# A graph kernel's adjacency matrices: turned by VectorE in 32x32 blocks after a strip load, in place of TensorE transposes

## The diff under test

The adjacency of a group is loaded by four transfers, one for each 32 partitions. Partition b of strip s receives, from each row 32k+b, the 32 columns from 32s on and the 32 from 128+32s on, 128 bytes each, so that the 32x32 blocks already stand in their turned places. VectorE then turns each block within itself, one instruction a graph, from `adj_sb` to a new tile `adjT`. The TensorE transposes and their four turns in the PSUM rotation are gone, and the edge product reads `adjT` in SBUF. The turning stands in VectorE's order ahead of `nodes_lo` (in group 0: ahead of the first edge product), and the load of a group waits for the turning of the group before.

```diff
--- before.py
+++ after.py
@@ -40,16 +40,15 @@
 KDIST = 4 * ROWS
 
 
-(T0, T1, M0, M1, M2, C0, C1, SR, D0, D1, D2, D3, J0, J1, J2, J3, N0, N1) = range(18)
-J = (J0, J1, J2, J3)
+(T0, T1, M0, M1, M2, C0, C1, SR, D0, D1, D2, D3, N0, N1) = range(14)
 D = (D0, D1, D2, D3)
-FRONT = 18
-
-
-BANK = {T0: 0, T1: 1, M0: 2, M1: 0, M2: 1, C0: 2, C1: 0, SR: 1, D0: 2, D1: 0, D2: 1, J0: 2, J1: 0, J2: 1,
-        J3: 2, N0: 0, N1: 1}
-BEFORE = {M1: T0, M2: T1, C0: M0, C1: M1, SR: M2, D0: C0, D1: C1, D2: SR, J0: D0, J1: D1, J2: D2, J3: J0,
-          N0: J1, N1: J2, T0: N0, T1: N1, M0: J3}
+FRONT = 14
+SQ = 32
+
+
+BANK = {T0: 0, T1: 1, M0: 2, M1: 0, M2: 1, C0: 2, C1: 0, SR: 1, D0: 2, D1: 0, D2: 1, N0: 0, N1: 1}
+BEFORE = {M1: T0, M2: T1, C0: M0, C1: M1, SR: M2, D0: C0, D1: C1, D2: SR, N0: D1, N1: D2, T0: N0, T1: N1,
+          M0: D0}
 
 (CV_BB, CV_B, CV_AB, CV_A, CV_CB, CV_C) = range(6)
 CONV = 6
@@ -124,7 +123,8 @@
         xc_lo = sb("xc_lo", [P, tiles * P], F32R)
         nm_hi = sb("nm_hi", [P, tiles * P], F32R)
         nm_lo = sb("nm_lo", [P, tiles * P], F32R)
-        adj_sb = sb("adj_sb", [P, GB, 2, nodes])
+        adj_sb = sb("adj_sb", [P, 2, GB, nodes])
+        adjT = sb("adjT", [P, GB, 2, nodes])
         edge = sb("edge", [P, GB, 2, nodes])
         msg = sb("msg", [P, tiles, MS])
         stage = sb("stage", [P, 2, 2, GB, SLOT])
@@ -178,7 +178,8 @@
 
 
         x_in = [sem(f"x_in{i}") for i in range(2)]
-        adj_in = [sem(f"adj_in{b}") for b in range(GB)]
+        adj_in = sem("adj_in")
+        adj_turned = sem("adj_turned")
         out_stored = [sem(f"out_stored{h}") for h in range(2)]
 
         front_done = sem("front_done")
@@ -351,17 +352,18 @@
 
             x_groups = x.rearrange("(g b) (t p) c -> g p b t c", b=GB, p=P)
             o_groups = out.rearrange("(g b) (t p) c -> g p b t c", b=GB, p=P)
-            a_graphs = adj.rearrange("(g b) (t p) m -> g b p t m", b=GB, p=P)
+            a_strips = adj.rearrange("g n m -> (g n) m").rearrange(
+                "(g k b) (t s a) -> g s b t k a", k=GB * nodes // SQ, b=SQ, s=P // SQ, a=SQ)
 
             def step(it, par, front, back, load):
                 g = 2 * it + par
                 first = isinstance(it, int) and g == 0
                 second = isinstance(it, int) and g == 1
                 if front:
-                    for b in range(GB):
-
-                        wait(sp, front_done, FRONT * (g - 1) + J[b] + 1)
-                        sp.dma_start(adj_sb[:, b, :, :], a_graphs[g, b]).then_inc(adj_in[b], 16)
+                    wait(sp, adj_turned, GB * g)
+                    for s in range(P // SQ):
+                        sp.dma_start(adj_sb[s * SQ:(s + 1) * SQ].rearrange("b t g (j a) -> b t (g j) a", a=SQ),
+                                     a_strips[g, s]).then_inc(adj_in, 16)
                 if first:
                     load_x(0, 1, 1)
                 if back and not second:
@@ -847,11 +849,19 @@
                                            v[:, :, src * ROWS:(src + 1) * ROWS])
                 last.then_inc(stage_ready, 1)
 
+            def turn_adjacency(g):
+
+                wait(dve, edge_ready, GB * g)
+                dve.wait_ge(adj_in, 16 * (P // SQ) * (g + 1))
+                for b in range(GB):
+                    dve.transpose(adjT[:, b], adj_sb[:, :, b, :]).then_inc(adj_turned, 1)
+
             def edge_weights(g, b):
                 dve.wait_ge(exp_ready, GB * g + b + 1)
-                dve.wait_ge(front_done, FRONT * g + J[b] + 1)
+                dve.wait_ge(adj_turned, GB * g + b + 1)
                 v = edge[:, b].rearrange("p t n -> p (t n)")
-                dve.tensor_tensor(v, fbk[BANK[J[b]]][:], v, ALU.mult).then_inc(edge_ready, 1)
+                dve.tensor_tensor(v, adjT[:, b].rearrange("p t n -> p (t n)"), v, ALU.mult)\
+                   .then_inc(edge_ready, 1)
 
             def leaves_lo(g, n):
                 wait(dve, conv_done, CONV * g)
@@ -931,6 +941,8 @@
                     gathered_lo(0)
                 elif back:
                     finish(slot_two_before(it, par), gb - 1, 1)
+                if front and not first:
+                    turn_adjacency(g)
                 if front:
                     nodes_lo(par, g, 0)
                     nodes_lo(par, g, 1)
@@ -946,6 +958,7 @@
 
                     halve_state()
                     sum_taps()
+                    turn_adjacency(0)
                     edge_weights(0, 0)
                     edge_weights(0, 1)
                     filters_lo(B)
@@ -1045,7 +1058,6 @@
                      C1: (h1_ready, 4, 4), SR: (rows_ready, 1, 1), N0: (nm_lo_ready, 2, 1),
                      N1: (nm_lo_ready, 2, 2)}
             for b in range(GB):
-                freed[J[b]] = (edge_ready, GB, b + 1)
                 freed[D[b]] = (exp_ready, GB, b + 1)
 
             def front_bank(use, g):
@@ -1115,16 +1127,6 @@
                                          start=True, stop=True)
                         if mt == 1:
                             last.then_inc(front_done, 1)
-
-            def turn_adjacency(g, b):
-
-                bank = front_bank(J[b], g)
-                pe.wait_ge(adj_in[b], 16 * (g + 1))
-                for mt in range(2):
-                    for nt in range(2):
-                        last = pe.transpose(bank[:, mt * nodes + nt * P:mt * nodes + (nt + 1) * P],
-                                            adj_sb[:, b, nt, mt * P:(mt + 1) * P], ident[:])
-                last.then_inc(front_done, 1)
 
             def gather(g, h):
 
@@ -1258,9 +1260,6 @@
                     gate_end(Z0, 2, 0)
                     gate_end(IN0, 0, 0)
                 if front:
-                    turn_adjacency(g, 0)
-                    turn_adjacency(g, 1)
-                    turn_adjacency(g, 2)
                     pe.wait_ge(exp_ready, GB * g + GB)
                 if back:
                     gate_state(1 - par, gb, 1)
@@ -1268,9 +1267,6 @@
                     gate_start(1 - par, R1, 1, 1)
                     xc_is_ready(gb, 1)
                     gate_end(R1, 1, 1)
-                if front:
-                    turn_adjacency(g, 3)
-                if back:
                     pe.wait_ge(rz_ready, 4 * gb + 1)
                     gate_start(1 - par, Z1, 2, 1)
                     gate_end(Z1, 2, 1)
```

## What the kernel has to compute

```python
h = relu(layernorm(x))                       # (32, 256, 128)
xc = transpose(h, (0, 2, 1))
c = bn2(conv17(relu(bn1(conv1(xc)))))        # 17 taps over the nodes
x_conv = transpose(relu(c + xc), (0, 2, 1))
s = h @ w_se.T + b_se                        # (.., 256, 3)
dist = sq[:, :, None] + sq[:, None, :] - 2 * einsum('bnd,bmd->bnm', s, s)
A = exp(-dist) * adj                         # adj: (32, 256, 256) of 0 and 1
msg = relu(h @ w_msg.T + b_msg)
x_nmp = einsum('bnm,bmd->bnd', A, msg)
# GRU cell: gates r, z, n from [x_conv, x_nmp] and from h
return x + (1 - z) * n + z * h
```

## Where the time went without the edit

| what | value |
|---|---|
| median of three runs | 354.23 us |
| the profiled execution | 353.83 us, its span 351.8 us |
| granted TensorE clock, mean | 0.982 |
| TensorE busy | 320.8 us (91%) |
| VectorE busy | 256.6 us (73%) |
| ScalarE busy | 154.9 us (44%) |
| GpSimd busy | 117.6 us (33%) |
| DMA, mean over the span | 54 GB/s |
| chain that ended last | PE 68%, DVE 16%, issue 6%, ACT 4% |

### One profiled run, no edit

How to read it: one execution, slowest core, us unless ns; L and a number is a source line. 1 busy time by engine, 2 the same in 40 slices (tenths; PEclk the granted TensorE clock), 3 DMA queues, 4 the chain that set the end, 5 groups by cost and what they waited for, 6 DMA issues and landing times.

```text
span 351.8 us, 6309 instructions
## 1 busy us (share of the span) xinstructions
PE 320.8 (91%) x2077; PEld 286.3 (81%) x2077; DVE 256.6 (73%) x552; ACT 154.9 (44%) x289; POOL 117.6 (33%) x92
## 2 busy tenths in 40 slices
PE   0475599999999999999999999999999999999992
PEld 0374599789987799789988899889988999789981
DVE  2669995798479866898379857898489847484344
ACT  1245714662355504752356505742457325560240
POOL 2209035620536033710635051710644052603200
PEclk9998699999999999999999999999999999999998
DMA  6733101040402122040303021031103020002002
GB/s 209 216 91 85 37 10 51 1 121 1 121 0 92 32 61 61 2 119 30 90 0 95 25 61 58 5 114 31 30 0 119 0 60 0 1 0 61 0 0 60
DMA packets 29031, 18.90 MB, mean 54 GB/s; under 512 B 3155, under 2 KB 28886, under 8 KB 28886
## 3 DMA queue, kind: packets, MB, share of 16 engines
q1 hardware_dynamic: 27718, 18.62, 17.9%
q10 hardware_dynamic: 1296, 0.07, 0.3%
HBM read 14.49 MB, written 4.19 MB: 53 GB/s over the span
## 4 chain that ended last, share of the span: by engine, by line
PE 68%; DVE 16%; issue 6%; ACT 4%; DMA 2%; ACTq 2%; DVEq 1%
PE conv_bank L1007 41%; PE gate_bank L1007 9%; PE front_bank L1094 5%; PE front_bank L1136 4%; PE front_bank L1007 2%; DMA bn<-in_L_gnn_bn_m 2%; DVE edge L854 2%; PE gate_bank L1174 2%; PE front_bank L1125 2%; ACT leaf_hi L571 2%; DVE scratch L885 2%; PE front_bank L1077 2%; DVE leaf_lo L686 1%; DVE stats L758 1%; DVE scratch L882 1%
## 5 line engine op out<-in xcount | busy, mean ns | idle before, releaser
L1007 PE MATMUL conv_bank<-leaf_hi,filt_hi 128*128 128x256 f32 x320 | 95.0, 297 | 5.2 <-DVE leaf_lo L686 4.2
L1007 PE MATMUL conv_bank<-leaf_lo,filt_hi 128*128 128x256 f32 x320 | 91.9, 287 | 0.0
L1007 PE MATMUL conv_bank<-leaf_hi,filt_lo 128*128 128x256 f32 x320 | 91.7, 287 | 0.0
L1007 PEld LDWEIGHTS conv_bank<-leaf_hi,filt_hi 128*128 128x128 f32 x320 | 61.2, 191 | 8.1 <-issue 6.4
L453 POOL TENSOR_TENSOR scratch<-hT,scratch 128x512 f32<-128x512 f32 x16 | 24.5, 1560 | 117.3 <-DVE scratch L797 117.3
L1007 PEld LDWEIGHTS conv_bank<-leaf_lo,filt_hi 128*128 128x128 f32 x320 | 61.1, 191 | 0.0
L1007 PEld LDWEIGHTS conv_bank<-leaf_hi,filt_lo 128*128 128x128 f32 x320 | 61.0, 190 | 0.0
L788 DVE SCALAR_TENSOR_TENSOR hT_lo<-front_bank,hT_hi 128x512 fp32r<-128x512 f32 x16 | 11.0, 690 | 35.4 <-ACT hT_hi L607 35.4
L537 ACT ACTIVATE scratch<-scratch,ih_bias 128x512 f32<-128x512 f32 x16 | 11.6, 725 | 42.1 <-DVE scratch L885 42.1
L1136 PE MATMUL front_bank<-edge,msg 128*128 128x256 f32 x128 | 28.9, 379 | 0.0
L468 POOL TENSOR_TENSOR sect<-Xe,sect 128x544 f32<-128x544 f32 x8 | 10.9, 1356 | 51.2 <-ACT sect L634 51.2
(11 more groups left out here) (157 smaller groups left out, 784.4 us busy)
## 6 DMA issues: line engine op xcount, KB each, us to landing
adj_sb<-in_adj SPq DMA_DIRECT2D x32, 256.0 KB, 2.9
x_ring<-in_x SPq DMA_DIRECT2D x8, 512.0 KB, 3.9
out<-x_ring SPq DMA_DIRECT2D x16, 256.0 KB, 2.3
scratch<-in_L_gnn_conv_w SPq DMA_DIRECT2D x1, 1088.0 KB, 7.4
edge<-in_L_gnn_w_ih SPq DMA_DIRECT2D x1, 384.0 KB, 7.8
edge<-in_L_gnn_w_hh SPq DMA_DIRECT2D x1, 192.0 KB, 5.7
edge<-in_L_gnn_conv_w ACTq DMA_DIRECT2D x1, 64.0 KB, 3.3
edge<-in_L_gnn_w_msg SPq DMA_DIRECT2D x1, 64.0 KB
```

The lines of the kernel that those rows point to most:

```text
L1007: last = pe.matmul(out_ap, lhs, rhs, start=start and n == 0, stop=stop and n == len(terms) - 1)
```

## Timing with the edit

Run time went up by 0.77%.

The changed kernel took 357.27 us (357.20 to 357.52, four runs), the kernel before 354.24 us beside it: a ratio of 1.0077, 95% interval 1.006 to 1.0094. That is 3.0 us, or 0.8%, slower. The profiled execution took 357.52 us, its span 355.7 us, against 353.83 and 351.8 us: these two executions lie 3.7 us apart, the medians 3.0.

What follows compares the result with a forecast made beforehand. VectorE and TensorE were taken to bound the kernel in turn, VectorE ending each step. 354.2 + 2.8 (group 0) - 2 (group 7) = 355.0; with some GpSimd contention 355.3 us, range 352.3 to 361.

Steps and rivals of the forecast that it cites:

- VectorE's transposes in groups 1 to 7: Four 128x512 transposes a group, 2.8 us, ahead of line 788 in VectorE's 4.98 us gap: claimed free.
- TensorE's transposes in groups 1 to 6: Removing 2.2 us a group in the step's second half: taken as 0, since VectorE's line 885 still ends the step.
- Group 0: VectorE's transposes stand ahead of the edge products at 32.82, where TensorE waits for VectorE: 2.8 us paid.
- Group 7: No further group's statistics are computed; VectorE had waited 4.49 us for the transposes: about 2 us come back.
- The loads: 8,192 pieces of 128 B a group at 36 ns take 18.6 us, claimed to fit in a 39 us step.

## Looking back

### Why the forecast of a slight loss was right, and what it missed

The kernel was forecast to go from 354.2 to 355.3 us, because the TensorE work saved lies where VectorE sets the end of a step, VectorE's new work lies in a gap, and only group 0 pays. It measured 357.27 us, 3.0 us slower. The direction and the reason for no gain were right; the size was off by 2 us, for a term that the sum didn't have, the granted clock of TensorE.

**The main cause.** Nothing is gained because a step ends at VectorE. TensorE's waits for VectorE's last gate operation grew from 0.8 to 10.9 us over the program, most of the 13 us of transposes saved in groups 1 to 6 (six times 2.2). The loss has two parts. Step 1, which carries the cost of group 0, ended 2.1 us later; steps 2 and 7 and the end gave back 1.0 us. The larger part, which no term of the forecast held, is the granted TensorE clock: behind two of the six waits of 1.5 to 1.8 us it fell to half (1.2 GHz) for more than 3 us, and those steps took 1.5 and 1.4 us longer. Giving TensorE sixteen unread transposes a group, with the small loads and VectorE's transposes unchanged, brought the waits to 0.3 us, steps 2 to 7 to a clock of 1.00 and the time to 354.75 us, against 356.97 and 357.27 us for the changed kernel in its two sets of runs. That is 2.2 to 2.5 us back by adding work (2.0 to 2.4 us when each kernel is set against the kernel before beside it); some 0.7 us of it came in group 0. That the clock makes the difference is read in the profiled executions; the unprofiled ones give only a mean over the whole program, and it doesn't order their times (the changed kernel took 356.19 us at a mean of 0.964 and 357.52 us at 0.969).

**VectorE's transposes in groups 1 to 7: free, as said.** They were priced at 2.8 us a group and took 2.48 us, in a gap that had 2.6 us or more to spare behind them from group 2 on. With them left out, TensorE still waited 10.6 us, and the steps at full clock took 38.8 to 38.9 us instead of 38.9. The median of that kernel was 354.36 us, no less than before the change, but 2.6 to 2.9 us less than the changed kernel's; its profiled execution took 356.14 us and doesn't show what the others, down to 352.88 us, saved. So "free" holds for the steps that were profiled. The slack is smaller, though: in two other profiled kernels with these transposes VectorE stood some 4 us in step 4 for an unknown reason, and 0.8 us of it came through.

**TensorE's transposes in groups 1 to 6: worth nothing, as said.** The step of the argument that failed is the unspoken one, that waiting costs nothing. The forecast put TensorE's longer waits at 0, and two of them were followed by a half clock, 2.9 us together. With group 0 alone loaded and turned as before the change, one execution with 11.6 us of such waits and no clock drop took 354.18 us, the time of before; other runs of the same program went to 357.46 us.

**Group 0: charged 2.8 us, measured 2.1 us.** Two things are in it. VectorE works without a gap there, and TensorE's first product of the 17-tap convolution started at 40.41 instead of 38.90 us. And TensorE, without transposes to do between the distances and the convolution, stood 9.55 instead of 4.22 us. The clock came back to full at about 45.5 instead of 42 us. With group 0 turned by TensorE as before, that product started at 39.47 us and step 1 ended 1.5 us earlier than in the changed kernel. With VectorE's transposes left out and the products still reading the adjacency in SBUF, nothing came back: the first two products then took 3.44 us beside GpSimd. So the price is not that of the transposes alone. In the timelines, changed kernel first, then the one before (with GpSimd's operations beside its first products):

```profile
32.96 2.48 DVE L857 STREAM_TRANSPOSE adjT<-adj_sb 128x512 f32<-128x512 f32 x4
...
40.41 0.55 PE L1020 MATMUL conv_bank<-leaf_hi,filt_hi 128*128 128x256 f32 x1 [9.55 <-DVE leaf_lo L688]
```

```profile
32.31 2.95 POOL L324 TENSOR_TENSOR scratch<-scratch 128x512 f32<-128x512 f32 x2
32.82 1.27 DVE L854 TENSOR_TENSOR edge<-front_bank,edge 128x512 f32<-128x512 f32 x2
...
38.90 0.55 PE L1007 MATMUL conv_bank<-leaf_hi,filt_hi 128*128 128x256 f32 x1 [4.22 <-DVE leaf_lo L686]
```

**Group 7: 2 us forecast, 0.3 us measured in its step.** The edge products did start 2.2 us earlier in their step, but the first three took 3.76 us instead of 1.89 us. Timeline of the changed kernel:

```profile
306.19 1.55 POOL L478 TENSOR_TENSOR diff<-sect 128x816 f32<-128x816 f32 x1 [0.22 <-POOL sect L471]
307.06 3.76 DVE L863 TENSOR_TENSOR edge<-adjT,edge 128x512 f32<-128x512 f32 x3 [2.31 <-ACT edge L544]
307.70 1.98 POOL L480 TENSOR_TENSOR diff<-sect 128x804 f32<-128x804 f32 x1
```

They ran while GpSimd was at work; the slowest took 2.02 us, where the same operation takes 0.69 us otherwise. Before, they began at 304.57 us, just after GpSimd's last operation ended. The Trainium skill, "VectorE: DVE Perf Modes", section "Two Vector instructions with no wait between them", says that VectorE's second SBUF read interface is shared with GpSimd. The traces agree. The slow products read both inputs from SBUF, and in group 0 the two cases stand side by side. Before the change two products with one input in PSUM took 1.27 us beside GpSimd's tensor_tensor operations there; without any turning two products with both inputs in SBUF took 3.44 us beside the same operations. The forecast counted the move of the adjacency from PSUM to SBUF at nothing.

**The loads.** Charged 36 ns a piece and put down as harmless; the queue's packets averaged 21.6 ns, the pieces among them, and no transpose waited. With rows of 1 KB in their place the kernel took 356.24 us, 0.7 to 1.0 us less than the changed kernel, with an interval that overlaps. Whether the small pieces cost up to about 1 us or nothing stays open.

**The sum by the profile.** 2.1 (group 0) - 0.3 (step 2) + 2.9 (two low clocks) - 0.3 (step 7) - 0.4 (tail) = 4.0 us, between spans of 351.8 and 355.7 us. The medians differ by 3.0 us only. Without the two low clocks the sum is 1.1 us, just what was forecast, and that is luck: group 7 and the end gave back 0.7 us and not 2, step 2 gave back 0.3 us uncounted, and group 0 cost 0.7 us less than charged. What stays open: with group 0 turned as before and TensorE kept busy as well, the kernel took 355.11 us, no less than with TensorE kept busy alone (354.75 us), and 0.8 us above the kernel before beside it. In its profiled execution the whole rest stands in step 4, behind VectorE's unexplained stall.

### What to carry to other kernels

Before taking work off an engine, find what ends the stage: here 17.5 us of TensorE work were worth nothing, since VectorE ended each step. Then ask what the engine's longer waits do to its clock; a TensorE that ran gapless at full clock has something to lose, and here a filler in the wait was faster than the wait. Look at the granted clock by short stretches behind each wait: the mean over the program didn't order the times here. And when an operand moves from PSUM to SBUF, look at what GpSimd does at that moment.

### What the hardware showed that was not expected

- Waits of 1.5 to 1.8 us between long busy stretches were followed by a half clock in two of six cases of one profiled execution and in one of six of three others. In all four the wait at the start of step 3 (1.75 to 1.81 us) was among those. In a fifth, with six waits of 1.5 to 2.2 us, none was followed by it. The drop came 0.9 to 1.5 us after TensorE had started again.
- With sixteen transposes added a group as the fill none of steps 2 to 7 showed a clock below 1.00. The Trainium skill, "TensorE: Matmul & The Clock Gate", section "Part 4: PE-mode transpose", says that transposes don't count as TensorE activity in the same way. Here the clock held with them as a fill between other products; no run had transposes alone there, or another fill to compare.
- VectorE turned a 128x512 fp32 tile in 32x32 blocks in 0.67 us (median of 32), about as long as its products of two such tiles take (0.69 us). Beside GpSimd's operations in group 0 four of them took 2.48 us, as everywhere else, while two products of SBUF tiles took 3.44 us there instead of 1.24.
- Transfers of 256 KB took a median of 6.1 us to land in 128-byte pieces, against 2.9 us in 1 KB rows.
